# Graph attention layer: attention probabilities turned by VectorE in 32x32 blocks and placed by DMA, softmax of all four graphs one cycle ahead

### Which function is being tuned?

```python
B, S, H = x.shape                       # 64, 128, 256; HEADS = 8, HEAD_DIM = 32
nx = _layernorm(x, ln1_g, ln1_b)
q = (nx @ Wq + bq).reshape(B, S, HEADS, HEAD_DIM)
k = (nx @ Wk + bk).reshape(B, S, HEADS, HEAD_DIM)
v = (nx @ Wv + bv).reshape(B, S, HEADS, HEAD_DIM)
scores = jnp.einsum('bqhd,bkhd->bhqk', q, k) / np.sqrt(HEAD_DIM)
scores = jnp.where(adj_mask[:, None, :, :], scores, NEG)
attn = jax.nn.softmax(scores, axis=-1)
out = jnp.einsum('bhqk,bkhd->bqhd', attn, v).reshape(B, S, H)
x = x + (out @ Wo + bo)
nx = _layernorm(x, ln2_g, ln2_b)
return x + (jax.nn.gelu(nx @ W1 + b1, approximate=False) @ W2 + b2)   # W1: 256x1024
```

### What does the change do?

TensorE's transposes of the probabilities and the two copies of each graph go. In their place VectorE transposes each graph's probabilities in 32x32 blocks within the partitions (`prob_squares`), into one of two buffers `prob_blocks`, and SyncE issues 16 DMAs per graph (`turn_probs`), each of which moves one block row of all heads, 32 partitions x 1 KB, to its place in `pT`, which now holds all four graphs. The softmax of all four graphs of group i+1 runs in cycle i. `h_f32` loses its buffer and takes that of the probabilities, so `gelu` waits for the block transposes, and the maxima of the next group wait for `h_lo`, which is GpSimd's alone. PSUM banks and the order of work on each engine are laid out anew. The last cycle does the MLP of its group without halves. Before the loop, the MLP weights, whose staging now lies in `pT`, are split before the first maxima.

```diff
-PT = 0
 XT = 0
-X2T = 4
-DOWN_BANKS = (6, 6, 7, 6)
-LAST_DOWN_BANKS = (6, 7, 6, 6)
-END_BANKS = (7, 6, 7, 6)
-QK_BANKS = (6, 7, 0, 1)
-V_BANKS = (0, 1, 0, 1)
+X2T = 0
+DOWN_BANKS = (6, 7, 6, 7)
+QK_BANKS = (6, 2, 3, 0)
+V_BANKS = (1, 0, 1, 0)
+BIAS = 4
 SCORES = 2
-UP_BANKS = (2, 3, 4, 5, 2, 3, 6, 6)
-END_UP_BANKS = (2, 3, 0, 1)
+UP_BANKS = (2, 3, 4, 5, 2, 3, 4, 5)
...
-        h_f32 = sb("h_f32", [P, FC, TOK])
-        stage_b = h_f32[:, 0:FC // 2, :].rearrange("p a b -> p (a b)").rearrange("p (c n) -> p c n", c=KC)
-        stage_c = h_f32[:, FC // 2:FC, :].rearrange("p a b -> p (a b)").rearrange("p (c n) -> p c n", c=FC)
+        pT = sb("pT", [P, G, R, HEADS, S // R])
+        stage_b = pT[:, 2:4, :, :, :].rearrange("p g a h q -> p (g a h q)").rearrange("p (c n) -> p c n", c=KC)
+        stage_c = pT[:, 0:2, :, :, :].rearrange("p g a h q -> p (g a h q)").rearrange("p (c n) -> p c n", c=FC)
...
+        h_f32 = prob[:, :, :, :].rearrange("p g h s -> p (g h s)").rearrange("p (f t) -> p f t", f=FC)
         row_min = sb("row_min", [P, G, HEADS])
         row_sum = sb("row_sum", [P, G, HEADS])
         inv_sum = sb("inv_sum", [P, G, HEADS])
-        pT = sb("pT", [P, HEADS, S])
+        prob_blocks = sb("prob_blocks", [P, 2, R, HEADS, S // R])
...
+            def turn_probs(i, j, blocks, attended):
+                hold_for(sp, blocks_ok, blocks, sp_passed)
+                wait(sp, pe_pv, attended)
+                if isinstance(i, int) and i == 0:
+                    wait(sp, ff_lo_ok, KC + 2)
+                    wait(sp, ff_mm, 1)
+                for a in range(R):
+                    for b in range(R):
+                        sp.dma_start(pT[b * D:(b + 1) * D, j, a, :, :],
+                                     prob_blocks[a * D:(a + 1) * D, j % 2, b, :, :]).then_inc(pT_in[j], 16)
...
                 load_x_res(i + 1, 0, ahead[0])
                 load_group(i + 2, two_ahead)
+                load_x_res(i + 1, 1, ahead[1])
+                turn_probs(i + 1, 0, i * G + G + 1, i * G + 1)
                 store(i - 1, 0, behind[0])
-                load_x_res(i + 1, 1, ahead[1])
-                for j in range(1, G):
-                    store(i - 1, j, behind[j])
+                turn_probs(i + 1, 1, i * G + G + 2, i * G + 2)
+                store(i - 1, 1, behind[1])
+                turn_probs(i + 1, 2, i * G + G + 3, i * G + 3)
+                store(i - 1, 2, behind[2])
+                turn_probs(i + 1, 3, i * G + G + 4, i * G + 4)
+                store(i - 1, 3, behind[3])
...
+                    if m is not None and b == 0:
+                        wait(pe, y_ok, Y_START + m * G - 1)
+                    if m is not None and b in (1, 2):
+                        wait(pe, h_ok, m * FC + 4 + b)
...
-            def transpose_probs(i, j, with_next):
-                if j == 0:
+            def attend(i, j):
+                if j > 0:
+                    wait(pe, x2_ok, i * G + j)
+                else:
                     wait(pe, v_ok, i * 3 + 3)
                     wait(pe, v3_ok, i + 1)
-                if j == 3 and with_next:
-                    wait(pe, v_ok, i * 3 + 3 + 2)
-                for c in range(KC):
-                    if j == 2 and with_next:
-                        wait(pe, qk_ok, i * 4 + 4 + KC + c + 1)
-                    wait(pe, prob_n_ok, i * G * KC + (j * KC + c + 1))
-                    for r in range(R):
-                        last = pe.transpose(ps[:, PT + c, r * P:(r + 1) * P], prob[:, j, c * R + r, :], ident[:, :])
-                    last.then_inc(pe_pT, 1)
-            def attend(i, j):
-                if j == 1 or j == 3:
-                    wait(pe, x2_ok, i * G + j)
-                wait(pe, pT_a_ok, i * G + (j + 1))
-                wait(pe, pT_b_ok, i * G + (j + 1))
+                wait(pe, pT_in[j], i * 256 + 256)
                 for c in range(KC):
                     for r in range(R):
                         h = c * R + r
                         last = pe.matmul(ps[r * D:(r + 1) * D, ATT, c * P:(c + 1) * P], v_sb[:, j, h * D:(h + 1) * D],
-                                         pT[:, h, :], start=True, stop=True)
+                                         pT[:, j, :, h, :], start=True, stop=True)
                 last.then_inc(pe_pv, 1)
...
+            def up_and_attend(i, m, with_next):
+                mlp_up(m, 0)
+                mlp_up(m, 1)
+                wait(pe, y_ok, Y_START + m * G)
+                attend(i, 0)
+                mlp_up(m, 2)
+                project(i, 0)
+                mlp_up(m, 3)
+                attend(i, 1)
+                mlp_up(m, 4)
+                project(i, 1)
+                mlp_up(m, 5)
+                attend(i, 2)
+                mlp_up(m, 6)
+                project(i, 2)
+                if with_next:
+                    transpose_x(i + 1)
+                mlp_up(m, 7)
+                attend(i, 3)
             def cycle(i):
                 m = i - 1
-                mlp_up(i, m, 0)
-                mlp_up(i, m, 1)
-                transpose_probs(i, 0, True)
-                mlp_up(i, m, 2)
-                wait(pe, y_ok, Y_START + m * G - 1)
-                attend(i, 0)
-                mlp_up(i, m, 3)
-                transpose_probs(i, 1, True)
-                mlp_up(i, m, 4)
-                project(i, 0)
-                mlp_up(i, m, 5)
-                attend(i, 1)
-                mlp_up(i, m, 6)
-                transpose_x(i + 1)
-                mlp_up(i, m, 7)
-                project(i, 1)
-                wait(pe, h_ok, m * FC + 6)
-                scores(i, 1)
-                q_k(i + 1, m)
-                wait(pe, qk_ok, i * 4 + 4 + 1)
-                mlp_down(m, 0, DOWN_BANKS[0])
-                transpose_probs(i, 2, True)
+                wait(pe, max_ok, i * G * KC + G * KC)
+                up_and_attend(i, m, True)
+                q_k(i + 1, m, (0,))
+                project(i, 3)
+                q_k(i + 1, m, (1, 2, 3))
+                values(i + 1, (0,))
+                wait(pe, h_ok, m * FC + FC)
                 scores(i + 1, 0)
-                attend(i, 2)
-                values(i + 1, (0, 1))
-                wait(pe, y_ok, Y_START + m * G + 1)
-                mlp_down(m, 1, DOWN_BANKS[1], range(4))
-                transpose_probs(i, 3, True)
-                project(i, 2)
-                mlp_down(m, 1, DOWN_BANKS[1], range(4, 6))
-                attend(i, 3)
-                values(i + 1, (2, 3))
-                project(i, 3)
-                mlp_down(m, 1, DOWN_BANKS[1], range(6, FC))
+                values(i + 1, (1, 2, 3))
+                mlp_down(m, 0)
+                scores(i + 1, 1)
                 wait(pe, x2_ok, i * G + G)
-                mlp_down(m, 2, DOWN_BANKS[2])
-                wait(pe, y_ok, Y_START + m * G + 2)
-                mlp_down(m, 3, DOWN_BANKS[3], range(4))
-                wait(pe, max_ok, i * G * KC + G * KC + 2 * KC)
+                mlp_down(m, 1)
+                mlp_down(m, 2)
+                wait(pe, v_ok, i * 3 + 6)
+                wait(pe, v3_ok, i + 2)
                 mlp_transpose(i)
-                mlp_down(m, 3, DOWN_BANKS[3], range(4, FC))
+                mlp_down(m, 3)
...
+            def gelu(m, f, blocks=True):
+                wait(act, pe_w1, m * FC + (f + 1))
+                if f % 2 == 0 and blocks:
+                    wait(act, blocks_ok, m * G + G + (f // 2 + 1))
...
+            def softmax(i):
+                exps(i, 0, 0)
+                value(i, 0)
+                exps(i, 0, 1)
+                value(i, 1)
+                exps(i, 1, 0)
+                value(i, 2)
+                exps(i, 1, 1)
+                for j in (2, 3):
+                    for c in range(KC):
+                        exps(i, j, c)
             def hidden(i, m, with_next):
+                attn_hi(i, 0)
                 gelu(m, 0)
                 hidden_hi(m, 0)
                 gelu(m, 1)
-                probs_T(i, 0)
+                attn_hi(i, 1)
                 hidden_hi(m, 1)
                 gelu(m, 2)
-                attn_hi(i, 0)
                 hidden_hi(m, 2)
                 gelu(m, 3)
-                probs_T(i, 1)
                 hidden_hi(m, 3)
                 gelu(m, 4)
+                attn_hi(i, 2)
                 hidden_hi(m, 4)
                 gelu(m, 5)
-                attn_hi(i, 1)
                 hidden_hi(m, 5)
                 gelu(m, 6)
                 if with_next:
                     copy_T(i + 1, xT_hi, XT, pe_xT, xT_hi_ok)
                 hidden_hi(m, 6)
                 gelu(m, 7)
+                attn_hi(i, 3)
                 hidden_hi(m, 7)
...
+                for b in range(2 * KC):
+                    q_k(i + 1, b)
+                softmax(i + 1)
...
-            def maxima(i, j, c):
+            def maxima(i, j, c, m=None):
                 if c == 0:
+                    if m is not None:
```

(249 more changed lines are left out.)

341 lines of the change are left out of this document (58 added, 283 removed).

### What did one profiled run look like?

How to read it: one execution, slowest core, us unless ns; L and a number is a source line. 1 busy time by engine, 2 the same in 40 slices (tenths; PEclk the granted TensorE clock), 3 DMA queues, 4 the chain that set the end, 5 groups by cost and what they waited for, 6 DMA issues and landing times.

```text
span 796.1 us, 20687 instructions
## 1 busy us (share of the span) xinstructions
PE 744.5 (94%) x6380; PEld 649.5 (82%) x6380; DVE 524.3 (66%) x2393; ACT 551.3 (69%) x1644; POOL 371.4 (47%) x448
## 2 busy tenths in 40 slices
PE   4876999999999999999999999999999999999898
PEld 3765788888888888888888888888888888888788
DVE  5367576757667685766768576676857667685562
ACT  3646676868677686867768686776868677686753
POOL 2246446453454635345463534546353454635241
PEclk9978899999999999999999999999999999999999
DMA  8010011100201010020101102011110101001000
GB/s 254 5 44 14 2 51 33 49 33 13 63 7 49 33 49 33 13 63 7 49 33 49 33 13 63 7 49 33 49 33 13 63 7 49 33 20 33 2 27 28
DMA packets 40467, 29.88 MB, mean 38 GB/s; under 512 B 13312, under 2 KB 40192, under 8 KB 40448
## 3 DMA queue, kind: packets, MB, share of 16 engines
q1 hardware_dynamic: 37360, 29.50, 12.1%
q10 hardware_dynamic: 3088, 0.14, 0.4%
HBM read 21.24 MB, written 8.39 MB: 37 GB/s over the span
## 4 chain that ended last, share of the span: by engine, by line
PE 82%; DVE 10%; ACT 3%; issue 3%; DMA 1%; ACTq 0%; DVEq 0%
PE ps L270 44%; PE ps L340 7%; PE ps L403 6%; PE ps L405 6%; PE ps L404 5%; PE ps L352 5%; PE ps L324 4%; PE ps L277 4%; ACT prob L621 3%; DVE st L768 1%; DMA g2c<-in_L_gnn_ln_g 1%; DVE x L855 1%; DVE y_out L871 1%; PE ps L462 1%; DVE prob L829 1%
## 5 line engine op out<-in xcount | busy, mean ns | idle before, releaser
L1093 POOL TENSOR_TENSOR prob<-prob,inv_sum 128x512 f32<-128x512 f32 x128 | 132.7, 1043 | 297.8 <-DVE inv_sum L837 297.7
L621 ACT ACTIVATE prob<-prob,row_min 128x128 f32<-128x128 f32 x512 | 198.7, 393 | 5.0 <-DVE row_min L829 5.0
L403 PE MATMUL ps<-w_hi,h_hi 128*128 128x256 f32 x512 | 148.6, 290 | 15.8 <-DVE y_out L871 10.0
L405 PE MATMUL ps<-w_hi,h_lo 128*128 128x256 f32 x512 | 144.8, 283 | 2.0 <-DVE h_lo L877 2.0
L404 PE MATMUL ps<-w_lo,h_hi 128*128 128x256 f32 x512 | 144.3, 282 | 0.0
L639 ACT ACTIVATE h_f<-ps,ff_bias 128x512 f32<-128x512 f32 (+1 forms) x136 | 90.1, 662 | 73.6 <-PE ps L270 72.8
L829 DVE CUSTOM_DVE_ANT_0 prob<-ps,mask 128x128 f32<-128x128 f32 x512 | 113.5, 285 | 14.4 <-PE ps L324 13.1
L403 PEld LDWEIGHTS ps<-w_hi,h_hi 128*128 128x128 f32 x512 | 96.6, 189 | 22.2 <-DVE y_out L871 12.8
L270 PE MATMUL ps<-x2T_hi,w_hi 128*128 128x512 f32 (+1 forms) x272 | 111.4, 412 | 1.5 <-ACT h_f L639 0.8
L270 PE MATMUL ps<-x2T_hi,w_lo 128*128 128x512 f32 (+1 forms) x272 | 103.5, 383 | 0.0
L405 PEld LDWEIGHTS ps<-w_hi,h_lo 128*128 128x128 f32 x512 | 96.6, 189 | 2.4 <-DVE h_lo L877 2.4
(11 more groups left out here) (89 smaller groups left out, 1570.0 us busy)
## 6 DMA issues: line engine op xcount, KB each, us to landing
x_in<-in_x SPq DMA_DIRECT2D x16, 512.0 KB, 3.7
x_res<-in_x SPq DMA_DIRECT2D x32, 256.0 KB, 2.7
out<-y_out SPq DMA_DIRECT2D x64, 128.0 KB, 1.7
h_f<-in_L_gnn_W SPq DMA_DIRECT2D x2, 1024.0 KB, 10.2
adj_in<-in_adj SPq DMA_DIRECT2D x16, 64.0 KB, 3.3
stage_a<-in_L_gnn_Wq SPq DMA_DIRECT2D x1, 256.0 KB, 5.3
stage_a<-in_L_gnn_Wk SPq DMA_DIRECT2D x1, 256.0 KB, 7.4
stage_a<-in_L_gnn_Wv SPq DMA_DIRECT2D x1, 256.0 KB, 7.7
```

The lines of the kernel that those rows point to most:

```text
L403: pe.matmul(ps[:, bank, 0:H], h_hi[:, f, rows], w2_hi[:, f, :], start=(f == 0), stop=False)
L405: return lambda: pe.matmul(ps[:, bank, 0:H], h_lo[:, f, rows], w2_hi[:, f, :], start=False, stop=(f == FC - 1))
L621: last = act.activation(prob[:, j, h, :], prob[:, j, h, :], ACT.Exp, bias=row_min[:, j, h:h + 1], scale=-1.0, accum_out=row_sum[:, j, h:h ...
L1093: nc.gpsimd.tensor_tensor(prob[:, j, hs, :], prob[:, j, hs, :], inv_sum[:, j, hs].unsqueeze(2).broadcast_to([P, R, S]), ALU.mult).then_inc ...
```

### What were the times without the change?

| | |
|---|---|
| median of 3 (lowest, highest) | 798.49 us (797.49, 799.73) |
| the profiled execution, its own time | 797.9 us |
| its span, mean granted TensorE clock | 796.1 us, 0.985 of full |
| TensorE matmul / weight load busy | 744.5 us (94%) / 649.5 us (82%) |
| VectorE busy | 524.3 us (66%) |
| ScalarE busy | 551.3 us (69%) |
| GpSimd busy | 371.4 us (47%) |
| chain that ended last | TensorE 82%, VectorE 10%, ScalarE 3%, issue 3%, DMA 1% |
| DMA queue q1, on which SyncE issues | 37360 packets, 29.50 MB, 12.1% of 16 engines' span |

### What did the forecast say?

TensorE, 94% busy, bounded the kernel at 46.4 us a cycle; the new order's serial work made about 44, DMA stalls added 3 to 5, giving 47.4. That is 15 us over 15 cycles, plus 7 for start and end: 820 us, range 778 to 865.

### Did it help?

Run time went up by 46.1%.

The changed kernel takes 1167.18 us (median of 4, 1165.63 to 1168.39) against 798.83 us for the kernel before in the same session. The ratio is 1.461, with a 95% interval of 1.458 to 1.464: 368 us slower.

The account below looks back on a forecast made before the run.

Parts of the forecast that it names:

- the sign: Whole kernel: slower than before, with chance 0.70, against faster 0.27 and same 0.03.
- What TensorE saves: TensorE: each graph's eight transposes go, 0.87 us a graph, 3.5 us per cycle, leaving TensorE alone about 43 us.
- the issues were priced as a delay: SyncE's new DMAs hold up the last block transpose and, behind it on VectorE, the first attention output: 3 to 5 us.
- the prediction's own 33 us of issues: SyncE: 64 issues take 33 us of each cycle, in order with the stores.
- The price of one issue: SyncE's queue: issues stand 0.51 us apart, so the 16 of a graph take 8 us.
- The estimate of 2 us to land: New DMAs: an estimated 2 us to land, on top of 8 us for issuing 16.
- The new order without the issues: Cycle without DMA stalls: exponentials start at some 27 us, values end at 41, x2 copy at 42, about 44 us.
- Both long terms of that sum: Cycle: some 27 us until the next group's exponentials start on ScalarE, then until 41 us for exponentials with the values.
- a wait that the prediction did name: VectorE: first attention output's low part waits behind the last graph's block transpose, itself about 1.4 us, and its buffer.
- The start and the end: Program's start (weights split before the first softmax) and end without halves: about 7 us more.
- The other side: SyncE issues these copies in 0.3 us or less: cycle 44.5 us, kernel about 780 us; chance of faster 0.27.

### Why was the prediction wrong?

The forecast was slower, 820 us with a range of 778 to 865; the sign was right and the size far too small. The main cause of the measured slowdown is that each graph's blocks are issued as 16 DMAs, one after the other on SyncE at 0.63 us each, in a loop with the softmax of the next group: 43 us for four graphs, followed by 26 us of work that cannot start before the last of them has landed and without which SyncE cannot start again. With the same bytes in one DMA per graph, which leaves out the placing of the blocks, the kernel took 859.8 us instead of 1167.2, so 307 of the 368 us come from the splitting into 16 DMAs, the lower clock that its waits brought included.

**What TensorE saves.** The prediction took 3.5 us of transposes off a cycle. They did go, and this term bought nothing, since TensorE was no longer the limit: it is busy 69% of the span.

**The step that failed: the issues were priced as a delay, not as a link of a loop.** The prediction put the start of the next group's exponentials at some 27 us into the cycle, let the issues hold up one output on VectorE, and added 3 to 5 us. It never followed the order round: the last graph's attention product stands ahead of the next group's scores on TensorE and needs the last of 64 issues, and the next group's first issue needs those scores. The sum of the loop in the trace is 42.7 us of issues with the stores between them, 1.4 us until the last blocks have landed and TensorE has started on them, and 25.9 us of work: 70.0 us in the cycle that was read, 69.46 us on the mean of eleven. Moving that one attention product behind the scores, with its evictions and layernorm, and the next group's first block transpose ahead of the third graph's maxima, with every operation still done, took the cycle to 61.4 us and the kernel to 1055.9 us. The size of one issue was not the main fault: with the prediction's own 33 us of issues and 2 us to land, and the 26 us of work, the same sum gives an estimated 61 us a cycle; the prediction took 47.4.

**The price of one issue.** The prediction took 0.51 us from the loads at the start of the program. These copies, SBUF to SBUF over 32 partitions, are issued 0.63 us apart, 10.1 us for 16 and not 8. That is at most 8 us a cycle, a third of the 23 us by which the cycle grew. Why such an issue takes longer than one of the loads at the start was not tested. The estimate of 2 us to land was right: the median is 1.9 us. The Trainium skill, "DMA: Bandwidth & Descriptors", section "Measured (HBM→SBUF, 128 partitions, SWDGE, issued from GpSimd)", says that transfers under 64 KB are dominated by their descriptors. Its numbers are for another path and another queue, and for the transfer, not its issue; what compares with them is the landing, and there these runs agree in kind: 32 KB landed in 1.9 us and sixteen times as much in 2.9 us. The issue is a time beside that: 16 transfers of 32 KB held SyncE's queue for 10.0 us, one of 512 KB for 0.5 us.

**The new order without the issues.** The prediction made it 44 us a cycle, 2.4 us better than before, from a row of ScalarE's exponentials. With one DMA per graph it was 49.7 us, 3.3 us worse than before. Both long terms of that sum were too small. From the end of ScalarE's copy of x2 to its first exponential of the next group it took 31.6 us (403.26 to 434.87), not 27: the up products started right behind the copy, at 404.31 us, but GpSimd's last normalisation, VectorE's last block transpose, the layernorm statistics and the low part of the first attention output held the first projection until 411.27 us. The exponentials with the values took 16.1 us (386.15 to 402.22), not 14, with a pause of 2.9 us for the maxima of the last two graphs. Part of this is a wait that the prediction did name, VectorE's last block transpose ahead of the first attention output: moved behind the second residual, with one DMA per graph, it gave back 22 us (1.4 us a cycle). What each of the others costs was not measured apart.

**The start and the end** of the program were put at 7 us more, with no row for it; what the fifteen cycles leave of the 368 us is 22.

**The other side,** 780 us if one issue takes 0.3 us or less, did not apply, and would not have held: with only four of these issues a cycle the kernel still took 859.8 us.

**The clock** was not in the prediction. The mean granted clock fell from 0.985 to 0.821. Where it was lowest in the cycle that was read, TensorE stood still or had just done so, and with one DMA per graph, where TensorE waits less, it was 0.922. Its own share of the time was not measured apart, but the rows allow an estimate. Of the 26 us of work in the loop, 15 matmuls of the MLP at 0.21 us instead of 0.12 make 1.4 us, the last attention product at 1.1 us instead of the 0.6 before makes 0.5 us, the six matmuls of the first q product at 2.5 us instead of 1.5 make 1 us, and six of the values at 0.21 us instead of 0.12 make 0.5 us. By that estimate the clock has 3 to 4 of the 23 us by which the cycle grew: a consequence of the waits and a part of their price, but not the main cause.

### What carries over to other kernels?

When work moves from a busy engine to a queue of small DMAs, count the issues and multiply by the spacing of such issues, but then walk the order of every engine round one full cycle of the loop: a queue that is busy 62% of the time, as here, can still set the pace if the work that feeds it stands, in some engine's order, behind the work that it feeds. Here the 64 issues and the work behind them came to 69.5 us a cycle, where a cycle before, bound by TensorE, took 46.4. A cheap test is to send the same bytes in one transfer, without their placing: what the time falls by, 307 us here, is the price of the splitting, and what is left, 62 us, is the price of the rest of the change. A schedule that looks ahead by a whole cycle does not hide a latency if a product of the old group that waits for it stands ahead of the new group's scores: with that one product and the work that hangs on it moved behind them, the kernel took 1055.9 us instead of 1167.2.

### What did the runs show of the hardware?

- An SBUF to SBUF DMA of 32 partitions x 1 KB takes 0.59 us on SyncE's queue and follows the one before by 0.63 us; one over 128 partitions with 512 KB takes 0.47 to 0.50 us. So a DMA of a sixteenth of the bytes was no cheaper to issue, but dearer.
- The 512 KB in one DMA land in 2.9 us, the 32 KB in 1.9 us (medians, issue to landing).
- VectorE transposes 128x1024 float32 in 32x32 blocks in 1.24 us, a little less than twice the 692 ns of a 128x512 copy out of PSUM. The Trainium skill, "VectorE: DVE Perf Modes", section "The three transpose paths", says that VectorE turns independent 32x32 blocks and no whole 128x128 square; that is why the placing by DMA was needed, and here the placing, not the transpose, was dear.
- Where TensorE stood still, from 543 to 548 us, the granted clock read 0.50; in the next 5 us, with TensorE busy for 4.61 of them, it read 0.58, and in the 5 us behind those 1.00.
